# The end of a two-layer graph kernel: row sums as one-column products, the last products in halves and in two banks

## Chip, cores and metric

The kernel runs on one core of one Trainium2 chip. The metric is the device time of one execution in microseconds (us).

## The reference, cut to what matters

```python
# x: (32, 256, 256), adj: (256, 256), all float32; weights (256, 256), bias (256,)
def _L0(x, adj, weight, bias):                       # first layer
    y = einsum('nm,bmd->bnd', adj, x)
    return einsum('bnd,do->bno', y, weight) + bias
def _L1(x, adj, Wq, Wk, Wv):                         # second layer
    q, k, v = x @ Wq.T, x @ Wk.T, x @ Wv.T
    rel = einsum('bnd,bmd->bnm', q, k)
    rel = adj.T[None] * rel
    rel = rel / norm(rel, axis=2, keepdims=True)     # each row by its own length
    return einsum('bnm,bmd->bnd', rel, v)
x = layernorm(x + _L0(x, adj, weight, bias))
x = layernorm(x + _L1(x, adj, Wq, Wk, Wv))
```

## The kernel before, in words

There are B = 32 batches of 256 rows by 256 columns. A tile holds one batch as 128 partitions by two halves of 256 columns (t = 0 and 1), and most tiles exist three times (RING = 3), so that batch b uses slot b mod 3. Every matrix product is made of float32 values split in two parts: a high part, cut to fp32r by ScalarE (`x1T_hi`, `g_hi`, `v_hi`, `s_hi`), and the rest, which VectorE or GpSimd subtracts (`x1T_lo`, `g_lo`, `v_lo`, `s_lo`). A full product (`product`) is two halves of six matmuls: high by high, high by low, low by high, two of each.

For each batch the work runs through these stages. `y_product` and `h_product` are the first layer. `residual_1`, `statistics_1`, `variance_1`, `std_1`, `scale_and_shift_1` and `layernorm_1` give x1, the first layer's result, with `shift1` as the last small value that `layernorm_1` waits for. `x1_transpose` turns x1, `g_product` and `v_product` follow from it, and `rel_product` gives the scores in the bank `ps_rel`. `weigh` multiplies them by the adjacency into s. `square` squares s, `fold_squares` adds the two halves of the squares to `fold`, which is split in a high and a low part (`fold_hi`, `fold_lo`), and `sum_squares` multiplies these by a matrix of ones on TensorE, so that every partition of `ps_ssq` holds all row sums. `pick_sums` takes each partition's own from the diagonal on VectorE, `row_norm` is its root and `invert_norm` one over that. `o_product` multiplies s by v. `residual_2` scales by the inverse norm and adds x1, and `statistics_2`, `variance_2`, `std_2`, `scale_2`, `shift_2` and `layernorm_2` (on GpSimd) give the result x2, which SyncE stores.

The order on every engine is written out by hand. The steady part is a loop of `step` functions, in which five batches are under way; each engine runs its own `step` and the engines meet in semaphores. After the loop stands a tail, again by hand, for the batches that are still under way: 28, 29, 30 and 31 (B-4 to B-1). In the tail, TensorE runs the second half of o(29) only after rel(30), the row sums of 29 and the transposes of 31 (`o_product_halves` with `while_layernorm_and_split_run`). Then come g(31), v(31), rel(31), o(30), the row sums of 30, o(31) into the bank `ps_h`, and the row sums of 31. For the last batch VectorE makes `s_l` and both folding steps; at the very end VectorE normalises half 0 of x2(31) and ScalarE half 1, and the two halves are stored by SyncE's and ScalarE's queues.

A number in brackets after a stage is the batch: o(31) is the last product of batch 31.

Of the kernel before, what the change touches and what calls it, by code (L numbers as in the profile page):

```python
# [36 lines left out]
def gnn_two_layers(nc, x, adj, w, bias, wq, wk, wv, out):  # L37
# [26 lines left out]
    with ExitStack() as ctx:  # L64
# [21 lines left out]
        ones = sb("ones", [P, N], F32R)  # L86
        adj_w = sb("adj_w", [P, T, N])
# [38 lines left out]
        def o_bank(b):  # L126

            return ps_h if b.last else ps_o

# [26 lines left out]
        last_s_l_ready, last_fold_ready, last_fold_l_ready = sem("last_s_l_ready"), sem("last_fold_ready"), sem("last_fold_l_ready")  # L156
# [60 lines left out]
        def _(pe):  # L217
# [51 lines left out]
            def x1_transpose(b):  # L269
                if b.bank_reused:  # L270
                    pe.wait_ge(x1T_l_ready, b.b)
                pe.wait_ge(x1_ready, b.b + 1)
                transposed(ps_x1T, x1[b.slot]).then_inc(x1T_done, 1)
# [27 lines left out]
            def sum_squares(b):  # L301
# [4 lines left out]
                if b.last:  # L306
                    pe.wait_ge(last_fold_l_ready, 1)
                else:
                    pe.wait_ge(fold_l_ready, b.b + 1)
# [3 lines left out]
            def await_s_lo(b):  # L313
                if b.last:
                    pe.wait_ge(last_s_l_ready, 1)
                else:
                    pe.wait_ge(s_l_ready, b.b + 1)

            def o_product(b):

                if b.last:
                    pe.wait_ge(r_ready, B)
                elif b.bank_reused:
# [3 lines left out]
                product(o_bank(b), s_h[b.slot], s_l[b.slot], v_h[b.slot], v_l[b.slot],  # L327
                        await_stat_lo=lambda: await_s_lo(b)).then_inc(o_done, 1)

            def o_product_halves(b, between):  # L330

                operands = (ps_o, s_h[b.slot], s_l[b.slot], v_h[b.slot], v_l[b.slot])
                pe.wait_ge(r2_halves, 2 * b.b)
                pe.wait_ge(v_l_ready, b.b + 1)
                pe.wait_ge(s_h_ready, b.b + 1)
                product_half(0, *operands, await_stat_lo=lambda: await_s_lo(b))
                between()
                product_half(1, *operands).then_inc(o_done, 1)
# [580 lines left out]
```

## Time and profile before

| what | value |
|---|---|
| median of 3 runs | 326.13 us (325.89 to 326.72) |
| the profiled execution, whole | 325.53 us |
| its span, first to last instruction | 323.7 us |
| mean granted TensorE clock | 0.988 |
| TensorE matmul / weight load busy | 96% / 95% |
| VectorE busy | 80% |
| ScalarE / GpSimd busy | 61% / 63% |

All times in the rows are microseconds from the start of the span, so that 1.8 us of the whole execution lie around it. TensorE is full until it runs out of batches; its last matmul starts at 315.26 us, and what follows up to 323.7 us is the other engines' work for the last two batches and their stores.

### The profile page before, as it was taken

What the parts mean: (1) busy time and instruction counts of PE and PEld (TensorE: products, weight loads), DVE (VectorE), ACT (ScalarE), POOL (GpSimd) and SP (SyncE); (2) the same over time, 40 slices, a digit from 0 to 9 for tenths busy, and PEclk for the clock granted to TensorE, in tenths of its full rate; (3) what the DMA queues carried; (4) which work ended last, traced back from release to release, by engine and by line L of the source; (5) the groups of instructions that cost most, each with busy time, mean ns of one, the idle gap of its engine ahead of it and who ended that gap; (6) DMA issues with size and microseconds to landing.
All of it is one profiled execution on the core that took longest, in us unless ns stands there. A gap on an engine that the chain in (4) does not pass through costs nothing. (4 is left out here: it accounts for less than half of the span.)

```text
span 323.7 us, 8008 instructions
## 1 busy us (share of the span) xinstructions
PE 310.2 (96%) x2533; PEld 306.4 (95%) x2533; DVE 259.5 (80%) x813; ACT 198.3 (61%) x425; POOL 203.4 (63%) x226
## 2 busy tenths in 40 slices
PE   8699999999999999999999999999999999999990
PEld 7699999999999999999999999999999999999980
DVE  2476878888987787798778779977877998788795
ACT  3466566666576666666666666766666676665741
POOL 3616556667667666775676677567667766665542
PEclk9799999999999999999999999999999999999997
DMA  6500102110121210111121101112110111200003
GB/s 152 204 34 0 35 3 65 67 34 34 65 67 66 68 65 32 33 65 65 65 65 65 39 25 65 65 65 65 65 52 27 51 65 65 65 34 32 34 20 110
DMA packets 10576, 18.56 MB, mean 57 GB/s; under 512 B 1152, under 2 KB 2176, under 8 KB 10560
## 3 DMA queue, kind: packets, MB, share of 16 engines
q1 hardware_dynamic: 10192, 17.83, 16.2%
q0 software_dynamic: 80, 0.26, 0.8%
q10 hardware_dynamic: 288, 0.26, 0.2%
q8 instruction: 9, 0.15, 0.2%
q14 instruction: 7, 0.06, 0.1%
HBM read 9.96 MB, written 8.39 MB: 57 GB/s over the span
## 5 line engine op out<-in xcount | busy, mean ns | idle before, releaser
L812 POOL TENSOR_TENSOR x_l<-x_in,x_h 128x512 fp32r<-128x512 f32 x32 | 41.7, 1302 | 76.1 <-ACT x_h L416 76.1
L640 DVE CUSTOM_DVE_ANT_0 ssq_diag<-ps_ssq,ident 128x128 f32<-128x128 f32 x64 | 16.0, 288 | 39.6 <-PE ps_ssq L311 39.6
L818 POOL TENSOR_TENSOR xb<-x_in,bias_in 128x512 f32<-128x512 f32 x32 | 41.3, 1290 | 8.5 <-DMA bias_in<-in_L_gnn_bias_dram 3.8
L436 ACT ACTIVATE x<-r,shift,rstd 128x256 f32<-128x256 f32 x64 | 35.0, 595 | 18.5 <-DVE shift L607 17.5
L835 POOL TENSOR_TENSOR s_l<-s,s_h 128x512 fp32r<-128x512 f32 x31 | 40.3, 1299 | 9.2 <-ACT s_h L463 7.0
L828 POOL TENSOR_SCALAR x<-r,rstd,shift 128x256 f32<-128x256 f32 x62 | 34.7, 569 | 6.2 <-DVE shift L677 6.1
L451 ACT CAST gT_h<-ps_g 128x512 fp32r<-128x512 f32 x32 | 18.8, 587 | 30.2 <-PE ps_g L232 30.2
L463 ACT CAST s_h<-s 128x512 fp32r<-128x512 f32 x32 | 19.9, 621 | 26.0 <-DVE s L634 26.0
L849 POOL TENSOR_TENSOR fold_l<-fold,fold_h 128x256 fp32r<-128x256 f32 x31 | 22.9, 737 | 16.1 <-ACT fold_h L476 16.1
L422 ACT CAST yT_h<-ps_y 128x512 fp32r<-128x512 f32 x32 | 18.7, 585 | 20.7 <-PE ps_y L232 20.5
L224 PE MATMUL ps_rel<-gT_h,x1T_h 128*128 128x256 f32 x128 | 28.2, 302 | 0.0
L655 DVE SCALAR_TENSOR_TENSOR r<-ps_o,inv_norm,x 128x256 f32<-128x256 f32 x62 | 26.8, 474 | 0.0
L224 PE MATMUL ps_y<-adjT_h,x_h 128*128 128x256 f32 x128 | 26.4, 288 | 0.3 <-ACT adjT_h L510 0.3
L228 PE MATMUL ps_y<-adjT_l,x_h 128*128 128x256 f32 x128 | 26.3, 287 | 0.2 <-DVE adjT_l L577 0.2
L224 PE MATMUL ps_h<-w_h,yT_h 128*128 128x256 f32 x128 | 26.1, 286 | 0.0
L232 PE MATMUL ps_h<-w_h,yT_l 128*128 128x256 f32 x128 | 26.1, 286 | 0.0
L228 PE MATMUL ps_g<-x1T_l,a_h 128*128 128x256 f32 x128 | 25.9, 284 | 0.2 <-DVE x1T_l L577 0.2
L228 PE MATMUL ps_h<-w_l,yT_h 128*128 128x256 f32 x128 | 26.0, 285 | 0.0
L232 PE MATMUL ps_y<-adjT_h,x_l 128*128 128x256 f32 x128 | 26.0, 285 | 0.0
L224 PE MATMUL ps_g<-x1T_h,a_h 128*128 128x256 f32 x128 | 25.9, 283 | 0.1
L228 PE MATMUL ps_v<-wvT_l,x1T_h 128*128 128x256 f32 x128 | 25.8, 283 | 0.0
L224 PE MATMUL ps_v<-wvT_h,x1T_h 128*128 128x256 f32 x128 | 25.8, 283 | 0.0
(106 smaller groups left out, 1019.8 us busy)
## 6 DMA issues: line engine op xcount, KB each, us to landing
x_in<-in_x_dram SPq DMA_DIRECT2D x32, 256.0 KB, 2.6
out_dram<-x SPq DMA_DIRECT2D x31, 256.0 KB, 2.0
w_in<-in_L_gnn_weight_dram SPq DMA_DIRECT2D x1, 256.0 KB, 3.4
bias_in<-in_L_gnn_bias_dram POOLq DMA_DIRECT2D x1, 256.0 KB, 8.4
wv_in<-in_L_gnn_Wv_dram SPq DMA_DIRECT2D x1, 256.0 KB, 8.6
wq_in<-in_L_gnn_Wq_dram SPq DMA_DIRECT2D x1, 256.0 KB, 8.1
wk_in<-in_L_gnn_Wk_dram SPq DMA_DIRECT2D x1, 256.0 KB, 9.0
adj_in<-in_adj_dram ACTq DMA_DIRECT2D x1, 128.0 KB, 2.4
```

Source lines behind the costliest of these rows:

```text
L224: nc.tensor.matmul(result[:, j], stat_h[:, c, cut], mov_h[:, c], start=(c == 0), stop=False)
L228: nc.tensor.matmul(result[:, j], stat_h[:, c, cut], mov_l[:, c], start=False, stop=False)
L232: last = nc.tensor.matmul(result[:, j], stat_l[:, c, cut], mov_h[:, c], start=False, stop=(c == 1))
L436: last = nc.scalar.activation(x1[b.slot][:, t], r[b.slot][:, t], ACT.Identity, bias=shift1[b.slot][:, t:t + 1], scale=rstd1[b.slot][:, t:t ...
L451: nc.scalar.copy(gT_h[b.slot][:], ps_g[:]).then_inc(gT_h_ready, 1)
L463: nc.scalar.copy(s_h[b.slot][:], s[b.slot][:]).then_inc(s_h_ready, 1)
L655: nc.vector.scalar_tensor_tensor(r2[b.slot][:, t], o_bank(b)[:, t], inv_norm[b.slot][:, t:t + 1], x1[b.slot][:, t], ALU.mult, ALU.add).the ...
L812: nc.gpsimd.tensor_tensor(x_l[b.slot][:], x_in[b.slot][:], x_h[b.slot][:].bitcast(F32), ALU.subtract).then_inc(x_l_ready, 1)
L818: nc.gpsimd.tensor_tensor(xb[b.slot][:], x_in[b.slot][:], bias_in[:], ALU.add).then_inc(xb_ready, 1)
L828: nc.gpsimd.tensor_scalar(x2[b.slot][:, t], r2[b.slot][:, t], rstd2[b.slot][:, t:t + 1], shift2[b.slot][:, t:t + 1], ALU.mult, ALU.add).th ...
L835: nc.gpsimd.tensor_tensor(s_l[b.slot][:], s[b.slot][:], s_h[b.slot][:].bitcast(F32), ALU.subtract).then_inc(s_l_ready, 1)
L849: nc.gpsimd.tensor_tensor(fold_l[b.slot][:], fold[b.slot][:], fold_h[b.slot][:].bitcast(F32), ALU.subtract).then_inc(fold_l_ready, 1)
```

## The change

Everything is in the tail, except one memset for a column of ones. Step by step:

- x1(31): ScalarE normalises half 0 and GpSimd half 1. VectorE computes `shift1` of 31 before `g_lo(30)`, and ScalarE does half 0 before `v_hi(30)`.
- o(29) is one whole product again, ahead of the transposes of 31; rel(30) comes behind these.
- rel(31) goes half by half into two banks (`ps_rel`, `ps_g`), each half with its own semaphore. VectorE weighs the two halves apart, ScalarE casts and squares each, VectorE takes each half's low part.
- The row sums of 30 and 31 are matmuls of another kind (`row_sums`): the stationary operand is a 128x128 block of plain float32 squares, the moving one is the column of ones, and the result is one column, [128 rows, 1], which stands already where `row_norm` needs it. There is no fp32r split, no `fold_l`, and no `pick_sums` for these two batches. For 30 the sum is taken of `fold` (2 matmuls), for 31 of the two halves of the squares (4 matmuls). Both stand ahead of the products of 31.
- o(30) and o(31) each write their halves to two banks, and each half is announced (`o_0_done`), so that `residual_2` can begin with half 0.
- `shift_2(31)` is gone; GpSimd, behind `layernorm_2(30)`, normalises half 1 of x2(31), which ScalarE did.

```diff
         ones = sb("ones", [P, N], F32R)
+        one_col = sb("one_col", [P, 1])
...
+            def row_sums(result, squares):
+                for t in range(T):
+                    for c, part in enumerate(squares):
+                        last = nc.tensor.matmul(result[:, t:t + 1], part[:, t * P:(t + 1) * P], one_col[:],
+                                                start=(c == 0), stop=(c == len(squares) - 1))
+                last.then_inc(sum_done, 1)
...
-            def while_layernorm_and_split_run():
-                rel_product(batch(B - 2))
-                sum_squares(batch(B - 3))
-                x1_transpose(batch(B - 1))
-            o_product_halves(batch(B - 3), while_layernorm_and_split_run)
+            o_product(batch(B - 3))
+            sum_squares(batch(B - 3))
+            x1_transpose(batch(B - 1))
+            rel_product(batch(B - 2))
             g_product(batch(B - 1))
             v_product(batch(B - 1))
-            rel_product(batch(B - 1))
-            o_product(batch(B - 2))
-            sum_squares(batch(B - 2))
-            o_product(batch(B - 1))
-            sum_squares(batch(B - 1))
+            product_half(0, ps_rel, *rel, await_mov_lo=lambda: pe.wait_ge(gT_l_ready, B)).then_inc(last_rel_0_done, 1)
+            product_half(1, ps_g, *rel).then_inc(rel_done, 1)
...
+            product_half(0, ps_x1T, *weighed, await_stat_lo=lambda: pe.wait_ge(s_l_ready, B - 1)).then_inc(o_0_done, 1)
...
+            pe.wait_ge(fold_ready, B - 1)
+            row_sums(ps_ssq[:, 0, 0:T], (fold[(B - 2) % RING],))
+            product_half(1, ps_o, *weighed).then_inc(o_done, 1)
+            pe.wait_ge(norm_ready, B - 1)
+            pe.wait_ge(sq_ready, B + 1)
+            row_sums(ps_ssq[:, 1, 0:T], (s_sq[last.slot][:, 0], s_sq[last.slot][:, 1]))
...
+            product_half(0, ps_h, *weighed, await_stat_lo=lambda: pe.wait_ge(last_s_l_halves, 2)).then_inc(o_0_done, 1)
+            product_half(1, ps_y, *weighed).then_inc(o_done, 1)
...
+            act.wait_ge(last_s_0_ready, 1)
+            act.wait_ge(o_done, B - RING)
+            nc.scalar.copy(s_h[last.slot][:, 0], s[last.slot][:, 0]).then_inc(last_s_h_0_ready, 1)
+            nc.scalar.activation(s_sq[last.slot][:, 0], s[last.slot][:, 0], ACT.Square).then_inc(sq_ready, 1)
+            act.wait_ge(s_ready, B)
+            nc.scalar.copy(s_h[last.slot][:, 1], s[last.slot][:, 1]).then_inc(s_h_ready, 1)
+            nc.scalar.activation(s_sq[last.slot][:, 1], s[last.slot][:, 1], ACT.Square).then_inc(sq_ready, 1)
+            row_norm_of_column(batch(B - 2), ps_ssq[:, 0, 0:T])
+            row_norm_of_column(batch(B - 1), ps_ssq[:, 1, 0:T])
             std_2(batch(B - 2))
             std_2(batch(B - 1))
-            nc.scalar.activation(x2[last.slot][:, 1], r2[last.slot][:, 1], ACT.Identity,
-                                 bias=shift2[last.slot][:, 1:2], scale=rstd2[last.slot][:, 1:2]).then_inc(last_x2_1_ready, 1)
...
+                if not b_next:
+                    pool.wait_ge(shift1_ready, B)
+                    pool.wait_ge(r2_halves, 2 * (B - 1 - RING) + 2)
+                    last = batch(B - 1)
+                    nc.gpsimd.tensor_scalar(x1[last.slot][:, 1], r[last.slot][:, 1], rstd1[last.slot][:, 1:2],
+                                            shift1[last.slot][:, 1:2], ALU.mult, ALU.add).then_inc(last_x1_1_ready, 1)
...
-            fold_lo(batch(B - 2))
...
+            pool.wait_ge(rstd2_ready, B)
+            pool.wait_ge(stored[last.slot], 16 * last.uses)
+            nc.gpsimd.tensor_scalar(x2[last.slot][:, 1], r2[last.slot][:, 1], mv2[last.slot][:, 1, 0:1],
+                                    rstd2[last.slot][:, 1:2], ALU.subtract, ALU.mult).then_inc(last_x2_1_ready, 1)
```

The first place is TensorE's end, from the second half of o(30) on. In a row, the names are result<-moving,stationary and the shape is the result's; `x2` means two matmuls. Before:

```order
L224 MATMUL ps_o<-v_h,s_h 128x256 x2
L228 MATMUL ps_o<-v_l,s_h 128x256 x2
L232 MATMUL ps_o<-v_h,s_l 128x256 x2
L310 MATMUL ps_ssq<-fold_h,ones 128x256
L311 MATMUL ps_ssq<-fold_l,ones 128x256
L224 MATMUL ps_h<-v_h,s_h 128x256 x2
L228 MATMUL ps_h<-v_l,s_h 128x256 x2
L232 MATMUL ps_h<-v_h,s_l 128x256 x2
```

After:

```order
L320 MATMUL ps_ssq<-one_col,fold 128x1 x2
L228 MATMUL ps_o<-v_h,s_h 128x256 x2
L232 MATMUL ps_o<-v_l,s_h 128x256 x2
L236 MATMUL ps_o<-v_h,s_l 128x256 x2
L320 MATMUL ps_ssq<-one_col,s_sq 128x1 x4
L228 MATMUL ps_h<-v_h,s_h 128x256 x2
L232 MATMUL ps_h<-v_l,s_h 128x256 x2
L236 MATMUL ps_h<-v_h,s_l 128x256 x2
L228 MATMUL ps_y<-v_h,s_h 128x256 x2
```

The sums of 30 moved in front of the second half of o(30), those of 31 in front of o(31), where they stood behind it (another L310 and L311 as the last two matmuls of the program); and the second half of o(31) goes to `ps_y`.

The second place is VectorE's end. Before, from the inverse norm of 30 on, with what each instruction waits for in brackets:

```order
L646 RECIPROCAL inv_norm<-norm 128x2 [waits norm_ready]
L673 RECIPROCAL rstd<-std 128x2 [waits std2_ready]
L655 SCALAR_TENSOR_TENSOR r<-ps_o,inv_norm,x 128x256 [waits x2_halves,inv_norm_ready,o_done]
L655 SCALAR_TENSOR_TENSOR r<-ps_o,inv_norm,x 128x256
L640 ISA ssq_diag,ssq<-ps_ssq,ident 128x128 [waits sum_done]
L640 ISA ssq 128x1
L640 ISA ssq_diag,ssq<-ps_ssq,ident 128x128
L640 ISA ssq 128x1
L677 SCALAR_TENSOR_TENSOR shift<-mv,rstd 128x2 [waits rstd2_ready]
L660 BN_STATS st<-r 128x6 [waits r2_halves]
```

After, from the first half of the low part of s(31) on:

```order
L809 TENSOR_TENSOR s_l<-s,s_h 128x256 [waits last_s_h_0_ready,o_done]
L812 TENSOR_TENSOR s_l<-s,s_h 128x256 [waits s_h_ready]
L665 RECIPROCAL inv_norm<-norm 128x2 [waits norm_ready]
L668 SCALAR_TENSOR_TENSOR r<-ps_x1T,inv_norm,x 128x256 [waits inv_norm_ready,o_0_done,x2_halves]
L668 SCALAR_TENSOR_TENSOR r<-ps_o,inv_norm,x 128x256 [waits o_done]
L682 BN_STATS st<-r 128x6 [waits r2_halves]
L665 RECIPROCAL inv_norm<-norm 128x2 [waits norm_ready]
L682 BN_STATS st<-r 128x6 [waits r2_halves]
L668 SCALAR_TENSOR_TENSOR r<-ps_h,inv_norm,x 128x256 [waits inv_norm_ready,o_0_done,x2_halves]
```

The picking of the sums is gone from between the residual of 30 and its statistics, and the first half of the residual of 31 waits for half a product.

## Rows read from the trace of the kernel before

**Rows 1.** The chain that ended last: start us, us, what.

```profile
317.17 0.44 DVE r L655 x2
...
319.99 0.60 ACT x L568
```

**Rows 2.** Timeline, last two store issues; then DMA issues with KB each, us to landing.

```profile
320.62 0.37 ACTq L571 DMA_DIRECT2D out_dram<-x  x1
320.92 0.43 SPq L211 DMA_DIRECT2D out_dram<-x  x1
...
out_dram<-x ACTq DMA_DIRECT2D x1, 128.0 KB, 2.3
out_dram<-x SPq DMA_DIRECT2D x1, 128.0 KB, 2.4
```

**Rows 3.** Timeline, TensorE: start us, us, engine line op out<-in xcount [idle before <-releaser].

```profile
302.75 0.40 PE L224 MATMUL ps_o<-v_h,s_h 128*128 128x256 f32 x2
...
305.15 0.60 PE L243 MATMUL ps_x1T<-ident,x 128*128 128x128 f32 x4
...
306.52 0.47 PE L224 MATMUL ps_g<-x1T_h,a_h 128*128 128x256 f32 x2
...
309.88 0.40 PE L224 MATMUL ps_rel<-gT_h,x1T_h 128*128 128x256 f32 x2
...
313.02 0.47 PE L224 MATMUL ps_h<-v_h,s_h 128*128 128x256 f32 x2
...
314.56 0.40 PE L232 MATMUL ps_h<-v_h,s_l 128*128 128x256 f32 x2
...
315.26 0.28 PE L311 MATMUL ps_ssq<-fold_l,ones 128*128 128x256 f32 x1
```

**Rows 4.** Timeline, VectorE.

```profile
302.92 0.40 DVE L677 SCALAR_TENSOR_TENSOR shift<-mv,rstd 128x2 f32<-128x2 f32 x1
...
312.90 0.78 DVE L577 TENSOR_TENSOR s_l<-s,s_h 128x512 fp32r<-128x512 f32 x1 [0.26 <-ACT s_h L463]
...
315.88 0.28 DVE L640 CUSTOM_DVE_ANT_0 ssq_diag<-ps_ssq,ident 128x128 f32<-128x128 f32 x1
...
316.70 0.15 DVE L646 RECIPROCAL inv_norm<-norm 128x2 f32<-128x2 f32 x1
...
317.09 0.86 DVE L655 SCALAR_TENSOR_TENSOR r<-ps_h,inv_norm,x 128x256 f32<-128x256 f32 x2
```

**Rows 5.** Timeline, ScalarE and then GpSimd.

```profile
303.64 1.10 ACT L436 ACTIVATE x<-r,shift,rstd 128x256 f32<-128x256 f32 x2
...
316.41 0.20 ACT L480 ACTIVATE norm<-ssq 128x2 f32<-128x2 f32 x1 [1.65 <-DVE ssq L640]
...
302.56 0.74 POOL L849 TENSOR_TENSOR fold_l<-fold,fold_h 128x256 fp32r<-128x256 f32 x1 [0.52 <-ACT fold_h L476]
...
312.59 1.78 POOL L828 TENSOR_SCALAR x<-r,rstd,shift 128x256 f32<-128x256 f32 x2 [2.24 <-DVE shift L677]
...
319.32 1.20 POOL L828 TENSOR_SCALAR x<-r,rstd,shift 128x256 f32<-128x256 f32 x2 [1.68 <-DVE shift L677]
```

**Rows 6.** Groups by line and shape: busy us, mean ns; idle before.

```profile
L634 DVE TENSOR_TENSOR s<-ps_rel,adj_w 128x512 f32<-128x512 f32 x32 | 21.6, 676 | 1.8 <-PE ps_rel L232 1.5
L476 ACT CAST fold_h<-fold 128x256 fp32r<-128x256 f32 x32 | 13.0, 407 | 1.8 <-DVE fold L776 0.7
L828 POOL TENSOR_SCALAR x<-r,rstd,shift 128x256 f32<-128x256 f32 x62 | 34.7, 569 | 6.2 <-DVE shift L677 6.1
L354 PE MATMUL ps_o<-ones 128*128 128x256 f32 x14 | 3.4, 427 | 1.2 <-DVE ones L704 1.2
L310 PEld LDWEIGHTS ps_ssq<-fold_h,ones 128*128 128x128 f32 x32 | 6.1, 192 | 0.3 <-issue 0.3
```

**Rows 7.** Busy time in windows: A:B us, PE (count) PEld DVE ACT POOL, PEclk, DMA, GB/s.

```profile
310.00:315.00 5.00, 4.94 (x39) 4.50 (x37) 4.52 (x19) 2.63 (x7) 2.13 (x3) 1.00 0.00 2
319.00:320.00 1.00, 0.00 (x0) 0.00 (x0) 0.65 (x7) 0.31 (x2) 0.68 (x2) 0.84 0.19 70
```

More of the change, by code:

```diff
@@ L272, in x1_transpose @@
                 pe.wait_ge(x1_ready, b.b + 1)
+                if b.last:
+                    pe.wait_ge(last_x1_1_ready, 1)
                 transposed(ps_x1T, x1[b.slot]).then_inc(x1T_done, 1)
@@ L326, in o_product @@
                 pe.wait_ge(s_h_ready, b.b + 1)
[L327 to L338, printed above, removed]
+                product(ps_o, s_h[b.slot], s_l[b.slot], v_h[b.slot], v_l[b.slot],
+                        await_stat_lo=lambda: pe.wait_ge(s_l_ready, b.b + 1)).then_inc(o_done, 1)
             def step(b0, b1, b2, b3):
@@ L434, in layernorm_1 @@
                     act.wait_ge(r2_halves, 2 * (b.b - RING) + 2)
-                for t in range(T):
+                for t in range(1 if b.last else T):
                     last = nc.scalar.activation(x1[b.slot][:, t], r[b.slot][:, t], ACT.Identity,
@@ L500, in step, with row_norm_of_column @@
                 std_1(b0)
-                v_hi(b1)
-                layernorm_1(b0)
+                if b0.last:
+                    layernorm_1(b0)
+                    v_hi(b1)
+                else:
+                    v_hi(b1)
+                    layernorm_1(b0)
+            def row_norm_of_column(b, column):
+                act.wait_ge(sum_done, b.b + 1)
+                nc.scalar.activation(norm[b.slot][:], column, ACT.Sqrt).then_inc(norm_ready, 1)
             act.dma_start(adj_in[:, 1], adj_v[:, 1]).then_inc(adj_loaded, 16)
@@ L698, in step @@
                 variance_1(b0)
-                g_lo(b1)
-                if b4:
+                if b0.last:
                     shift_2(b4)
-                scale_and_shift_1(b0)
+                    scale_and_shift_1(b0)
+                    g_lo(b1)
+                else:
+                    g_lo(b1)
+                    if b4:
+                        shift_2(b4)
+                    scale_and_shift_1(b0)
             nc.vector.memset(ones[:].bitcast(F32), 1.0).then_inc(ones_ready, 1)
             nc.vector.memset(eps[:], EPS).then_inc(eps_ready, 1)
+            nc.vector.memset(one_col[:], 1.0).then_inc(one_col_ready, 1)
             dve.wait_ge(adjT_h_ready, 1)
@@ L778, in _ @@
-            pick_sums(batch(B - 2))
-            dve.wait_ge(fold_h_ready, B)
-            dve.wait_ge(sum_done, B - RING)
-            lo_part(fold_l[last.slot], fold[last.slot], fold_h[last.slot]).then_inc(last_fold_l_ready, 1)
-            invert_norm(batch(B - 2))
-            scale_2(batch(B - 3))
-            residual_2(batch(B - 2))
-            pick_sums(batch(B - 1))
-            shift_2(batch(B - 3))
+            dve.wait_ge(sq_ready, B - RING)
+            dve.wait_ge(s_l_ready, B - RING)
@@ new lines, in _ @@
+            dve.wait_ge(last_rel_0_done, 1)
+            nc.vector.tensor_tensor(s[last.slot][:, 0], ps_rel[:, 0], adj_w[:, 0], ALU.mult).then_inc(last_s_0_ready, 1)
+            v_lo(batch(B - 1))
+            scale_2(batch(B - 3))
+            dve.wait_ge(rel_done, B)
+            nc.vector.tensor_tensor(s[last.slot][:, 1], ps_g[:, 1], adj_w[:, 1], ALU.mult).then_inc(s_ready, 1)
+            shift_2(batch(B - 3))
+            dve.wait_ge(o_done, B - RING)
+            dve.wait_ge(last_s_h_0_ready, 1)
@@ L787, in _ @@
+            dve.wait_ge(o_0_done, 1)
+            dve.wait_ge(inv_norm_ready, B - 1)
+            residual_2_half(batch(B - 2), 0)
+            dve.wait_ge(o_done, B - 1)
+            residual_2_half(batch(B - 2), 1)
             statistics_2_half(batch(B - 2), 0)
```

118 lines of the change are left out of this document (61 added, 57 removed).

## The prediction

> **What bounds the kernel now.** I read the profile's page first: TensorE is full to its last matmul, so a change in the tail alone can win only in two ways, by letting TensorE reach its last product earlier, or by shortening what stands behind it. The chain of waits [rows 1] begins with VectorE's residual of batch 31 at 317.17 and goes through statistics and root to ScalarE's x2 half at 319.99 us. Behind it stand the last stores [rows 2]: issued at 320.62 (landing 2.3 later) and at 320.92 (2.4 later), which is 323.3 us; the span ends 0.4 us after that. SyncE's issue is the later one. The timelines then show three stretches.
>
> Front: the transposes of 31 start at 305.15, g(31) at 306.52, rel(31) at 309.88 [rows 3]. From the start of rel(31) to that of o(31) at 313.02 there are 26 matmuls in 3.14 us, 0.121 each; so a full product is 1.45 us and a half 0.72. Ahead of g(31) TensorE stands partly idle, since it waits for x1(31), whose two halves ScalarE makes one behind the other, 303.64 to 304.74 [rows 5].
>
> Middle: o(31) starts its last pair at 314.56 and is done at 314.96. The row sums follow at 315.26, then the picking at 315.88, the root at 316.41, the inverse at 316.70, and only then the residual, at 317.09, both halves in 0.86 us [rows 3 to 5]. So the finished product lies unused for 2.1 us. The second half of the residual starts at about 317.5.
>
> End: from there to SyncE's last issue are 3.4 us.
>
> **The change, part by part.** *Front.* `shift_2(27)` sits on VectorE from 302.92 to 303.32, which is just the end of GpSimd's `fold_l`, 302.56 to 303.30 [rows 4, 5]. The row shows a two-number instruction taking 0.40 us. Moved ahead, it is through before 302.56; but then `shift1(31)` meets the same `fold_l` and ends at about 303.32. Before, ScalarE started on x1 at 303.64; now at 303.35, with one half (0.60), while GpSimd does the other in 0.57 [rows 6]: x1(31) is there at 303.95 in place of 304.74. TensorE meanwhile does all of o(29), from 302.75 [rows 3], and the two row-sum matmuls: 302.75 + 1.45 + 0.24 = 304.43 for the transposes, 0.72 earlier. They end 0.60 later; a cast of 0.6 and a low part of 0.68 [rows 6] put x1T_l at 306.4. rel(30), now behind the transposes, covers that: 304.79 to 306.3 (with 0.08 of restart). g(31) needs its low operand at 306.55. Margin 0.15 us. g and v take 2.9 us, so rel(31) starts at 309.2, **0.7 us earlier**. Its own late operand, gT_l, is there at about 309.3 and needed at 309.45: again 0.15 of margin. If both covers fail by a few tenths, that much of the 0.7 is lost.
>
> The Trainium skill ("SBUF — State Buffer", section "Who interferes with whom") says that a VectorE instruction with two SBUF inputs and a GpSimd instruction that reads SBUF exclude each other, whoever comes first. By that, the trace agrees: 0.40 us, where the reciprocal of as many numbers takes 0.15 [rows 4]. It speaks against this change, which puts three more things on that port: `s_l` in halves, and a half of x1 and of x2 on GpSimd. What it would cost is the second rival below, worked out from rows.
>
> *Middle.* rel(31) takes 309.2 to 310.65; the first half of o(30) to 311.4. The squares of 30 must be folded by then: s(30), its cast on ScalarE, GpSimd's `s_l` (1.3) and `fold` (0.74) give 311.1, in time. Then come two one-column products of plain float32. The trace has no such product. Lower bound: the four transposes, 128-column matmuls of float32 data, take 0.60 together, and a single matmul 0.28 in full [rows 3], so they stand (0.60 - 0.28) / 3 = 0.11 apart. Upper bound from rows: a warm-up matmul which takes 0.43 in full [rows 6], nothing overlapped. I take 0.30: float32 that is multiplied is at least dearer than one that is moved, and a weight load alone is 0.19 [rows 6]. So 0.6 for two, and the second half of o(30) ends at 312.7. The four sums of 31 wait for both squares and for the root of 30. rel(31) is done at 310.8; VectorE is then busy with v_l(31), weighs half 1 at 311.5 to 311.9; ScalarE casts it and squares it, 0.41 each [rows 6], until 312.7, and takes the root of 30, 0.2 [rows 5], until 312.9. Four products, 1.2, from 312.95: 314.15. Then o(31): 1.45, restart 0.08, completion 0.16: done at 315.85. That is 0.9 us *later* than before. But the inverse norm is ready by 314.7, and the whole string of picking and root behind the product is gone. The low parts `s_l`, until about 313.1, no longer stop TensorE.
>
> VectorE's own queue: s_l done 313.1, residual of 30 (0.86), its statistics and the inverse to about 315.0, first half of the residual of 31 (its half product is done at 315.1), aggregates, statistics: 316.0. So VectorE and TensorE meet: the second half of the residual starts at 316.0 in place of 317.5. **1.5 us earlier.** If the columns cost only 0.11, VectorE alone gives 315.6; at 0.43, the formula 313.8 + 6 x 0.43 gives 316.4 (from 0.44 per column on, all six are on the path).
>
> *End.* From that start: residual 0.45, two small instructions of batch 30 and the statistics 0.6, aggregates 0.25, root 0.3 and hop, reciprocal 0.17 and hop: 1.9 us. Then GpSimd, which is just through with x2(30) (0.8 to 1.9 after the start), does half 1 of x2(31), 0.57, with 0.1 for the meeting with VectorE's half (two halves take 1.20 in such a meeting instead of 2 x 0.57) [rows 5]. ScalarE issues the store at 2.7. SyncE must first issue the store of 30 (x2(30) done at 1.9) and issues the other half at 2.35 to 2.4; both land at most 2.4 later. Last issue: 2.7 in place of 3.4. **0.7 us.** `shift_2(31)` and the wait of ScalarE for it, 0.2, are in that; GpSimd's 0.57 for ScalarE's 0.60 changes nothing.
>
> The first 0.7 us of the front is inside the 1.5, not beside it. Sum: 1.5 + 0.7 = 2.2 us. On the profiled execution's own time, 325.53, of which the span is 323.7, that is a span of 321.5 and 323.3 us; the median of the runs shown is 0.6 above that execution, so **323.9 us** for the median. The memset of one column stands at the start behind that of `ones`, which TensorE waits for [rows 6]; VectorE's next instruction waits for ScalarE's first cast, and even uncovered such a small instruction is 0.15.
>
> **Rivals.**
>
> 1. *TensorE's clock falls.* The granted clock is 1.00 (2.4 GHz) in 310 to 315 us and 0.84 as a mean over 319 to 320 [rows 7], so it fell to 1.2 GHz in that microsecond, with the engine idle since 315.5. One-column products and short waits (0.3 us before the sums of 31) leave it less busy. Against it: no idle time before the end is longer than 0.5 us. Price: o(31) at the pace of the 14 first matmuls (3.35 us, 0.22 apart, against 0.121) is 1.2 us more: 325.1.
>
> 2. *The shared port and the thin margins.* `x2(28)` took 1.78 us for two halves where 2 x 0.57 is usual, while VectorE had its `s_l`, 0.78 instead of 0.68, in it [rows 4, 5]. If GpSimd gets in between the two `s_l` halves, VectorE is 0.57 later at 313.1, of which 0.2 reach the residual; if it is in turn held by VectorE's x2 half, 0.3 more; and a front that is 0.3 late adds at most that. 0.7 together: 324.6.
>
> 3. *Dear columns: the side of slower.* With c us for a one-column product, the residual's second half starts at 313.8 + 6c. The gain of the end, 0.7, counts too, so it is even when 313.8 + 6c = 318.2, at c = 0.73. If a plain float32 product costs as much as two of the slow first matmuls in full, 2 x 0.43, c is 0.86 and the start 319.0: 0.8 us worse than before, 326.9; 1.0 us worse is reached at c = 0.9. Against it: float32 transposes at 0.11, and the slowest group of matmuls in the trace at 0.43. The Trainium skill ("FP8 and Floating Point Precision", "TensorE Precision Notes") says that true FP32 is four passes through the array. By that, as an estimate, four passes that each pay a load of 0.19 give c = 0.77 and a residual at 318.4: no gain, 326.3; at 0.11 a pass, c is 0.44 and the forecast's upper end stands. No row here shows which.
>
> 4. *The change does not do what it says:* what ends last is not this chain but the stores, which cannot come sooner since they queue behind each other. Against it: the three last stores (256, 128, 128 KB) are issued within 0.4 us both before and after, and landed in the 2.0 to 2.4 us that every one takes. Then 326.1.
>
> **How the numbers follow.** Forecast 0.70 (its own range 323.3 to 324.5: c from 0.11 to 0.43 gives 0.4 either way, the end 0.2). Rival 2 0.12, rival 1 0.05, rival 3 0.08 (half of it even, half slower, with 327.1 as its time at c = 0.9), rival 4 0.05. A measurement here can tell 0.3%, 1.0 us, from no change, so faster means below 325.15. Faster: 0.70 + 0.12 + half of rival 1, 0.84 in all; slower: half of rival 3, 0.04; within 0.3%: 0.12. The range that leaves out no more than 2 in 10: on the upper side it takes in rivals 2 and 1, to 325.1; below, 0.6 under the cheap end of the forecast for what I may have priced too high in the end, 322.8.
>
> **What would show it.** Right: TensorE's transposes of 31 near 304.4 and rel(31) near 309.2; columns of 0.1 to 0.43 each; the second residual half near 316.0 and the stores issued 2.7 behind it; a span of 321.5. Wrong in the front: an idle time in g(31) or rel(31) for x1T_l or gT_l. Wrong in the middle: columns above 0.44 with TensorE as releaser of the last residual, or VectorE's residual of 30 well behind 313.1. Wrong in the end: GpSimd's x2 half longer than 0.7, or a lower granted clock in o(31).

## The result, and the profile after

| | changed kernel | kernel before | ratio, with its 95% interval |
|---|---|---|---|
| first measurement, medians of 4 runs each | 322.65 us (322.38 to 324.56) | 326.43 us (325.89 to 327.12) | 0.9887 [0.9851, 0.9923] |
| second measurement (`e1_after_again`), medians of 6 and 29 runs | 324.61 us (324.19 to 325.02) | 327.39 us (326.18 to 328.83) | 0.9913 [0.9893, 0.9933] |

The kernel became faster, as forecast. The first median lies 1.25 us below the predicted 323.9 and 0.15 us below the range (322.8 to 325.1). The profiled execution took 322.38 us with a span of 320.4, where the forecast said 321.5.

The page of the changed kernel shows TensorE's share as it was, 97%. What changed is where the tail's rows stand. First TensorE, columns as in [rows 3]:

```profile
302.00 0.40 PE L228 MATMUL ps_o<-v_h,s_h 128*128 128x256 f32 x2
...
303.67 0.60 PE L247 MATMUL ps_x1T<-ident,x 128*128 128x128 f32 x4
...
305.54 0.40 PE L228 MATMUL ps_g<-x1T_h,a_h 128*128 128x256 f32 x2
...
308.44 0.40 PE L228 MATMUL ps_rel<-gT_h,x1T_h 128*128 128x256 f32 x2
...
310.59 0.50 PE L320 MATMUL ps_ssq<-one_col,fold 128*128 128x1 f32 x4
...
310.96 0.48 PE L228 MATMUL ps_o<-v_h,s_h 128*128 128x256 f32 x2
...
312.07 1.02 PE L320 MATMUL ps_ssq<-one_col,s_sq 128*128 128x1 f32 x8 [0.16 <-ACT norm L522]
...
312.95 0.48 PE L228 MATMUL ps_h<-v_h,s_h 128*128 128x256 f32 x2
...
313.52 0.40 PE L236 MATMUL ps_h<-v_h,s_l 128*128 128x256 f32 x2
...
314.23 0.40 PE L236 MATMUL ps_y<-v_h,s_l 128*128 128x256 f32 x2
```

Read such rows from a mark that the change doesn't touch: the start of o(29), 302.75 in [rows 3] and 302.00 here. From it, the transposes of 31 start after 1.67 us in place of 2.40, g(31) after 3.54 (3.77), rel(31) after 6.44 (7.13). The columns of 30 hold TensorE for 310.96 - 310.59 = 0.37 us and those of 31 for 312.95 - 312.07 = 0.88. Each of the 6 products written has two records, so the trace shows 4 and 8.

VectorE, as in [rows 4]; the picking of the sums has no row here any more:

```profile
302.24 0.32 DVE L626 SCALAR_TENSOR_TENSOR shift<-mv,rstd 128x2 f32<-128x2 f32 x1
...
311.09 0.39 DVE L699 SCALAR_TENSOR_TENSOR shift<-mv,rstd 128x2 f32<-128x2 f32 x1
...
314.01 0.48 DVE L668 SCALAR_TENSOR_TENSOR r<-ps_h,inv_norm,x 128x256 f32<-128x256 f32 x1
314.41 0.24 DVE L691 BATCH_NORM_AGGREGATE mv<-st 128x2 f32<-128x6 f32 x2
314.56 0.40 DVE L682 BATCH_NORM_STATS2 st<-r 128x6 f32<-128x256 f32 x1
314.87 0.47 DVE L668 SCALAR_TENSOR_TENSOR r<-ps_y,inv_norm,x 128x256 f32<-128x256 f32 x1
...
316.79 0.41 DVE L842 TENSOR_SCALAR x<-r,mv,rstd 128x256 f32<-128x256 f32 x1
```

The first half of the last residual starts 0.09 after TensorE is done with the first half of o(31), 313.92. The second half starts at 314.87, with VectorE busy up to it and TensorE done at 314.63: the two engines meet, VectorE 0.24 behind. Then GpSimd, as in [rows 5], and the stores, as in [rows 2]:

```profile
302.67 0.56 POOL L901 TENSOR_SCALAR x<-r,rstd,shift 128x256 f32<-128x256 f32 x1
...
316.86 1.36 POOL L941 TENSOR_SCALAR x<-r,mv,rstd 128x256 f32<-128x256 f32 x1
...
317.23 0.41 SPq L215 DMA_DIRECT2D out_dram<-x  x1
318.25 0.36 ACTq L590 DMA_DIRECT2D out_dram<-x  x1
...
out_dram<-x SPq DMA_DIRECT2D x1, 128.0 KB, 2.0
out_dram<-x ACTq DMA_DIRECT2D x1, 128.0 KB, 1.7
```

GpSimd's half of x1(31) costs 0.56, as [rows 6] say. Its half of x2(31) costs 1.36, and ScalarE's store waits for it. That store lands in 1.7 us, where the last one of [rows 2] took 2.4.

Last, the windows, as in [rows 7]. TensorE is less full at the end, and its clock stayed at 2.4 GHz until it was done:

```profile
310.00:315.00 5.00, 4.47 (x37) 4.09 (x35) 4.81 (x18) 2.17 (x8) 2.92 (x5) 1.00 0.28 105
314.00:316.00 2.00, 0.63 (x6) 0.42 (x4) 1.92 (x9) 0.29 (x1) 0.29 (x1) 1.00 0.29 110
```

**Where the 3.3 us between the two spans went.** Cut each span at two marks: the start of the transposes of x1(0), and that of o(29).

| profiled execution | transposes of x1(0) start | from there to o(29) | from o(29) to the end |
|---|---|---|---|
| before | 19.44 | 283.31 | 20.95 |
| changed | 18.79 | 283.21 | 18.40 |
| difference | -0.65 | -0.10 | -2.55 |

So 2.55 us are the tail's, and 0.65 came before the first batch's transposes. The experiments show what that 0.65 is.

### The profile page after: what moved, and what is told of

The parts are those of the page before. It is cut to its first block, busy times and chain, and to the rows that moved or that the text cites. A ratio compares the mean times of both kernels' runs of the same rounds, so it can differ in the third digit from the quotient of the medians.

```text
span 320.4 us, 8010 instructions
## 1 busy us (share of the span) xinstructions
PE 309.6 (97%) x2541; PEld 306.3 (96%) x2541; DVE 258.6 (81%) x805; ACT 196.8 (61%) x423; POOL 204.4 (64%) x227
## 4 chain that ended last, share of the span: by engine, by line
PE 83%; issue 7%; POOL 5%; DMA 2%; ACT 1%; POOLq 1%; SPq 1%; ACTq 0%
PE ps_x1T L247 5%; PE ps_y L228 4%; PE ps_y L232 4%; PE ps_g L232 4%; PE ps_g L228 4%; PE ps_g L236 4%; PE ps_y L236 4%; PE ps_h L236 4%; PE ps_h L232 4%; PE ps_h L228 4%; PE ps_v L228 4%; PE ps_v L236 4%; PE ps_v L232 4%; PE ps_o L232 4%; PE ps_o L236 4%
## 5 line engine op out<-in xcount | busy, mean ns | idle before, releaser
L659 DVE CUSTOM_DVE_ANT_0 ssq_diag<-ps_ssq,ident 128x128 f32<-128x128 f32 x60 | 15.1, 289 | 39.3 <-PE ps_ssq L314 39.3
L888 POOL TENSOR_TENSOR fold_l<-fold,fold_h 128x256 fp32r<-128x256 f32 x30 | 22.2, 740 | 15.5 <-ACT fold_h L488 15.5
L236 PE MATMUL ps_v<-wvT_h,x1T_l 128*128 128x256 f32 x128 | 25.8, 283 | 0.0
```

Source lines behind the costliest of these rows:

```text
L236: last = nc.tensor.matmul(result[:, j], stat_l[:, c, cut], mov_h[:, c], start=False, stop=(c == 1))
L888: nc.gpsimd.tensor_tensor(fold_l[b.slot][:], fold[b.slot][:], fold_h[b.slot][:].bitcast(F32), ALU.subtract).then_inc(fold_l_ready, 1)
```

## The experiments

All are measured against the kernel before on the same chip: the medians and ratios are given with each, and the tail (from the start of o(29) to the end of the span) of the profiled execution. The middle third of the table above was 283.1 to 283.4 us in every one of them. Two executions with the same tail agree in it to 0.04 us (18.40 and 18.36 for the changed kernel, 20.95 and 20.99 for the kernel before and the one that only adds a memset). So tails can be compared to about 0.1 us, though each is read from a single execution.

**The changed kernel once more**, without an edit.

> The changed kernel once more, unaltered. Theory A (the gain is 2.5 us of the tail and the rest of the measured 3.8 us is what the first loads happen to take): 0.992 to 0.993 of before. Theory B (the whole 3.8 us belongs to the change): 0.988 to 0.989. In its trace I read the start of o(29) against that of before: under A it scatters by several tenths between executions of one kernel, under B it is 0.75 us earlier each time.

324.61 us, 0.9913 [0.9893, 0.9933], which holds theory A's value and leaves out theory B's. Its tail is 18.36, against 18.40 at first. But the span is 323.2 in place of 320.4. In both kernels' traces TensorE's transposes of the weight `wv_in` wait for that weight's load, and this is where executions come apart. First the changed kernel's first execution, then this one: the row of the transposes, and the busy time of a window behind it (columns as in [rows 7]).

```profile
10.66 0.68 PE L247 MATMUL ps_v<-ident,wv_in 128*128 128x128 f32 x4 [2.83 <-DMA wv_in<-in_L_gnn_Wv_dram]
...
12.00:16.00 4.00, 4.00 (x26) 4.00 (x26) 3.37 (x5) 2.37 (x5) 3.50 (x4) 0.68 0.37 132
```

```profile
12.43 1.12 PE L247 MATMUL ps_v<-ident,wv_in 128*128 128x128 f32 x4 [4.63 <-DMA wv_in<-in_L_gnn_Wv_dram]
...
12.00:16.00 4.00, 3.57 (x17) 3.57 (x18) 1.60 (x1) 2.66 (x5) 3.58 (x4) 0.50 0.37 132
```

The same code went on 1.8 us later. From there to the transposes of x1(0) it took 9.06 us in place of 8.13, with the granted clock at 0.50 (1.2 GHz) in the window where it was 0.68 before. So these transposes stand at 21.49 in place of 18.79: 2.7 us, of which 1.8 are the load's and 0.9 came with the lower clock.

**Only the column of ones and its memset.**

```diff
+        one_col = sb("one_col", [P, 1])
...
+            nc.vector.memset(one_col[:], 1.0).then_inc(one_col_ready, 1)
```

> Before, with the column of ones and its memset and nothing else, so that all later tiles stand 32 bytes further on. Theory A: no difference, 0.998 to 1.002. Theory B2 (the moved addresses make the first loads land sooner): 0.997 to 0.998, 0.65 to 0.75 us less, with the first layer's first transposes near 10.7 us instead of 11.3.

327.36 us, 0.9983 [0.9961, 1.0005]; tail 20.99, x1(0) at 21.68. The shifted addresses and the memset leave the tail as it was. In the whole time nothing can be told: the interval holds no change and also theory B2's 0.7 us.

**Only the front**: x1(31) on two engines, o(29) whole and ahead of the transposes, rel(30) behind them, and the orders of VectorE and ScalarE that belong to it (on ScalarE the cast of g(31) comes ahead of that of s(30); on VectorE the scores of 30 are weighed later). The rest of the tail as before. The cut shows TensorE's part.

```diff
-            o_product_halves(batch(B - 3), while_layernorm_and_split_run)
+            o_product(batch(B - 3))
+            sum_squares(batch(B - 3))
+            x1_transpose(batch(B - 1))
+            rel_product(batch(B - 2))
```

> Before, with the front part alone: x1(31) shared by ScalarE and GpSimd, shift1 first, o(29) whole and ahead of the transposes, rel(30) behind them, and VectorE's and ScalarE's order to match; the middle and the end as before. From the two traces, rel(31) starts 7.13 us after o(29) before and 6.44 after. If nothing behind it waits longer for others, the gain is those 0.7 us (0.998). Rival: s(30), its cast and GpSimd's low part come later in this order, so that o(31) is held by VectorE's queue as before and 0.3 us or less is left.

328.67 us, 1.0025 [1.0004, 1.0045]; tail 22.27, 1.3 *longer*, which neither the expectation (0.7 shorter) nor its rival (0.3 or less) had. The front itself works: rel(31) starts 6.46 after o(29), as in the changed kernel. The loss comes behind it. Timeline of this kernel (columns as in [rows 3]), in order of time, of ScalarE twice, VectorE and TensorE:

```profile
313.46 0.41 ACT L478 CAST fold_h<-fold 128x256 fp32r<-128x256 f32 x1 [1.58 <-POOL fold L853]
313.78 0.58 ACT L459 CAST v_h<-ps_v 128x512 fp32r<-128x512 f32 x1
314.39 0.69 DVE L583 TENSOR_TENSOR v_l<-ps_v,v_h 128x512 fp32r<-128x512 f32 x1 [2.17 <-ACT v_h L459]
...
316.48 0.48 PE L225 MATMUL ps_h<-v_h,s_h 128*128 128x256 f32 x2 [1.17 <-ACT s_h L465]
```

ScalarE waits 1.58 us for GpSimd's `fold` of 30, with the cast of v(31) queued behind it; VectorE waits 2.17 for that cast, and o(31) starts 1.17 late. The changed kernel has no such cast, since it sums the squares of 30 as columns. So the columns of 30 are probably also what makes the earlier front usable; no run has just the front and these.

**The same front, with v(31)'s cast ahead of that of `fold`.**

```diff
+            v_hi(batch(B - 1))
             fold_hi(batch(B - 2))
-            v_hi(batch(B - 1))
```

> The front alone once more, on the kernel before, but with ScalarE's cast of fold(30) behind its cast of v(31). In the front-only run this cast waited 1.6 us for GpSimd's fold and held v(31), VectorE's v_l(31), the scores of 31 and o(31) behind it. Theory: the front's 0.7 us is real but only a middle without the fold string can use it. Then this order gives back the 1.3 us that the front-only run lost, and o(31) is held by the low part of fold(30) (ready about 9.7 us after the start of o(29), product of ones 0.3) instead: o(31) starts 10.1 to 10.2 after o(29) against 10.27 before, tail 20.8 (before 20.95). Rival (the front is wrong in itself): the tail stays over 21.5.

327.01 us, 0.9984 [0.996, 1.0009]; tail 20.80. One line gives back 1.47 us, as expected. What is left of the front's 0.7 is 0.15: o(31) starts 10.11 after o(29) (before: 10.27), since TensorE still waits for the folds ahead of it.

```profile
313.90 0.36 PE L313 MATMUL ps_ssq<-fold_h,ones 128*128 128x256 f32 x1 [0.30 <-POOL fold_l L860]
314.21 0.40 PE L225 MATMUL ps_h<-v_h,s_h 128*128 128x256 f32 x2
```

**Only the columns of 31**: its row sums ahead of o(31), nothing else changed.

```diff
-            o_product(batch(B - 1))
-            sum_squares(batch(B - 1))
+            row_sums(ps_y[:, 0, 0:T], (last_sq[:, 0], last_sq[:, 1]))
+            o_product(batch(B - 1))
```

> Before, with only the row sums of 31 made as four one-column products (into ps_y) ahead of o(31); its folding and picking on VectorE and ScalarE left out. The squares of 31 are ready 0.4 us after TensorE comes to them, four products take 0.88 at the measured 0.22 each, so o(31) ends 1.0 us later than before, but the residual of 31 starts at about 315.9 instead of 317.1: 1.2 us less, 0.996. Rival (columns matter little, VectorE's queue is what ends last): 0.5 us less or under.

326.88 us, 0.9976 [0.9956, 0.9996]; tail 20.12, 0.83 shorter, between the expected 1.2 and the rival's 0.5. TensorE waits 0.39 for the squares, does the columns in 0.88, and so finishes o(31) later than before; the residual nevertheless starts 13.45 after o(29) in place of 14.34:

```profile
316.37 1.02 PE L318 MATMUL ps_y<-one_col,s_sq 128*128 128x1 f32 x8 [0.39 <-ACT s_sq L480]
...
317.25 0.48 PE L226 MATMUL ps_h<-v_h,s_h 128*128 128x256 f32 x2
...
319.03 0.86 DVE L668 SCALAR_TENSOR_TENSOR r<-ps_h,inv_norm,x 128x256 f32<-128x256 f32 x2
```

**The changed kernel without the early start of halves**: every half is weighed and added only when the whole product is done.

```diff
-            dve.wait_ge(o_0_done, 2)
+            dve.wait_ge(o_done, B)
```

(likewise for o(30) and for rel(31))

> The changed kernel, but VectorE takes up the scores of 31 only when both halves of rel(31) are done, and each residual of 30 and 31 only when both halves of its product are. Nothing else differs. By the changed kernel's trace the scores come 0.28 us later and with them the squares and columns; the first half of the last residual starts 12.95 us after o(29) instead of 12.01, the second, behind aggregates and statistics, 13.8 instead of 12.87. Expected 0.9 us over the changed kernel in the tail (19.3). If the halves are worth nothing because VectorE is busy anyway: 0.3 or less.

325.96 us, 0.997 [0.9945, 0.9995]; tail 19.54, 1.14 longer than the changed kernel's (expected 0.9):

```profile
317.89 0.48 DVE L668 SCALAR_TENSOR_TENSOR r<-ps_h,inv_norm,x 128x256 f32<-128x256 f32 x1 [0.64 <-PE ps_y L236]
...
318.76 0.47 DVE L668 SCALAR_TENSOR_TENSOR r<-ps_y,inv_norm,x 128x256 f32<-128x256 f32 x1
```

The second half of the residual starts 14.00 after o(29) in place of 12.87, and that is the whole loss. o(31) starts 0.42 later (11.37 after o(29) in place of 10.95), and VectorE then waits 0.64 for the half that it doesn't need yet.

**Three times as many columns**: each column product of 30 and 31 is done three times, each time written anew, so that the sums stay what they are: 12 more products.

```diff
-                for t in range(T):
+                for t in range(T * 3):
+                    t = t % T
```

> The changed kernel with each one-column product made three times over (12 more matmuls of this kind: 4 for batch 30, 8 for batch 31). At 0.19 to 0.22 each, the four of 30 go into the 0.4 us in which TensorE waits for the root of 30 and 0.35 behind it, the eight of 31 are in full on the path: 1.8 plus 0.35, about 2.1 us over the changed kernel. At the 0.30 that I had assumed it would be 3.2 us.

328.15 us, 1.0043 [1.002, 1.0065]; tail 21.76, 3.36 longer, where 2.1 was expected. 12 products for 31 take 2.6 us, 0.217 each, so the price per column is the same in long rows. With these and the 4 more of 30, o(31) starts 2.30 us later (13.25 after o(29) in place of 10.95). The windows tell the rest:

```profile
312.00:314.00 2.00, 2.00 (x20) 2.00 (x19) 1.56 (x5) 0.17 (x1) 1.07 (x2) 1.00 0.38 141
314.00:316.00 2.00, 2.00 (x16) 2.00 (x17) 0.33 (x2) 0.17 (x1) 0.00 (x0) 0.82 0.32 121
316.00:318.00 2.00, 2.00 (x11) 1.91 (x9) 1.11 (x5) 0.29 (x1) 0.00 (x0) 0.50 0.00 0
```

TensorE counts as busy without a gap, yet the granted clock goes from 1.00 to 0.50, 2.4 to 1.2 GHz, at the end of the 24 records of one column each. o(31) runs at that pace: 2.91 us from its start to its end, in place of 1.68. These 1.23 us and the 2.30, less the 0.24 by which VectorE was behind TensorE, are the loss to within 0.1. With 8 records, in the changed kernel, the clock stayed at 1.00.

**Half 1 of x2(31) on other engines, or in another form.** GpSimd's 1.36 us was the one number at the end that stood far from its forecast. In the first variant VectorE does both halves, in the second ScalarE does half 1 as before, with `shift_2(31)`; in the third it stays on GpSimd but is written as a multiply and an add, again with `shift_2(31)`:

```diff
-            nc.gpsimd.tensor_scalar(x2[last.slot][:, 1], r2[last.slot][:, 1], mv2[last.slot][:, 1, 0:1],
-                                    rstd2[last.slot][:, 1:2], ALU.subtract, ALU.mult).then_inc(last_x2_1_ready, 1)
+            nc.gpsimd.tensor_scalar(x2[last.slot][:, 1], r2[last.slot][:, 1], rstd2[last.slot][:, 1:2],
+                                    shift2[last.slot][:, 1:2], ALU.mult, ALU.add).then_inc(last_x2_1_ready, 1)
```

> The changed kernel with both halves of x2(31) on VectorE, one behind the other, nothing on GpSimd. In the changed kernel's trace VectorE's half took 0.41 and ended at 317.20, GpSimd's 1.36 and ended at 318.22. Here half 1 should end at 317.55, so ScalarE's store is issued 0.65 us sooner; SyncE's at 317.23 plus nothing. Expected 0.4 to 0.7 us under the changed kernel. Rival (the end is set by the stores' landing, not by their issue): no difference.

> The changed kernel with half 1 of x2(31) back on ScalarE, with shift_2(31) on VectorE ahead of it, as before. ScalarE's half takes 0.60 and starts 0.2 later than GpSimd's did, so it ends at about 317.6: 0.6 us before GpSimd's. Expected 0.4 to 0.6 us under the changed kernel. If my prediction's price for GpSimd (0.57 plus 0.1) had been right, it would be equal or 0.1 us over.

> The changed kernel with half 1 of x2(31) still on GpSimd, but as multiply and add with shift_2(31), the form of all its other halves, which take 0.57. If the form subtract-multiply is what takes 1.36, this half takes 0.57 (0.9 with a meeting with VectorE) and starts 0.2 later: 0.3 to 0.6 us under the changed kernel. If it is the meeting with VectorE on the shared port that makes 1.36 of 0.57, it takes 1.3 again and the time is 0.2 us over.

| half 1 of x2(31) by | median us, ratio | store issued by ScalarE, after o(29) | issue to end | tail |
|---|---|---|---|---|
| GpSimd, subtract and multiply (changed; median of the second measurement, tail of the first) | 324.61, 0.9913 [0.9893, 0.9933] | 16.25 | 2.15 | 18.40 |
| VectorE | 323.89, 0.9912 [0.9885, 0.9939] | 15.56 | 2.50 | 18.06 |
| ScalarE | 324.03, 0.9891 [0.9857, 0.9926] | 15.67 | 2.38 | 18.05 |
| GpSimd, multiply and add | 324.27, 0.9907 [0.9875, 0.9939] | 15.73 | 2.25 | 17.98 |

The whole runs can't tell the four apart. The tails tell the changed kernel from the three others, but not these from each other. GpSimd in the other form:

```profile
319.67 0.65 POOL L941 TENSOR_SCALAR x<-r,rstd,shift 128x256 f32<-128x256 f32 x1 [0.25 <-DVE shift L699]
```

0.65 in place of 1.36, for the same bytes and beside the same VectorE instruction. So the form costs it, not the meeting. VectorE takes 0.41 for the subtraction form. Each variant issues the store 0.5 to 0.7 earlier, but gains only 0.34 to 0.42, less than the 0.4 to 0.7 and 0.4 to 0.6 expected of the first two. In all three the last two stores stand 0.3 to 0.4 us apart in place of 1.0, and the last one takes 1.9 to 2.0 us to land in place of 1.7. That the one makes the other is likely, but no run changes the distance alone.

**The forms one by one.** Behind its last work GpSimd writes six more 128x256 tiles to scratch, from the same r2 and the same two numbers: multiply-add, subtract-multiply, multiply-subtract, add-multiply, subtract-add, multiply-add.

```diff
+                    (ALU.mult, ALU.add, mean, scale), (ALU.subtract, ALU.mult, mean, scale),
+                    (ALU.mult, ALU.subtract, mean, scale), (ALU.add, ALU.mult, mean, scale),
+                    (ALU.subtract, ALU.add, mean, scale), (ALU.mult, ALU.add, mean, scale))):
+                nc.gpsimd.tensor_scalar(probe[:, k], r2[last.slot][:, 1], by, then, first, second)
```

> The changed kernel, and behind GpSimd's half of x2(31) six more instructions of 128x256 on GpSimd, one after the other into a scratch tile, all with the same two per-partition operands (mean and 1/std), which differ in the pair of operations: multiply-add, subtract-multiply, multiply-subtract, add-multiply, subtract-add, multiply-add. They run when VectorE is idle, so no port is shared. If the pair decides: multiply-add 0.57, subtract-multiply 1.3 to 1.4. If the meeting with VectorE made the 1.36: all 0.57. The time of the whole says nothing (up to 5 us of extra work at the end).

One execution, 326.73 us. The group in the trace (ns, shortest, median, longest), and two instructions, multiply-add and subtract-multiply:

```profile
L949 POOL TENSOR_SCALAR probe<-r,mv,rstd x6: 548/885/1227, 318.9 to 323.7; 128x256 f32<-128x256 f32 x6
...
318.94 0.55 POOL L949 TENSOR_SCALAR probe<-r,mv,rstd 128x256 f32<-128x256 f32 x1
...
319.48 1.22 POOL L949 TENSOR_SCALAR probe<-r,mv,rstd 128x256 f32<-128x256 f32 x1
```

In order they take 0.55, 1.22, 1.22, 0.55, 1.23 and 0.55 us. VectorE is idle meanwhile. Each of the three forms with a subtraction costs 1.22, whether it comes first or second, and those without one cost 0.55.

**A better version.** It draws on what stands above: ScalarE does half 1 of x2(31); the root of 30 goes ahead of ScalarE's last cast; and the columns of 31 begin with the squares of half 0, into `ps_rel` and `ps_v`, while those of half 1 are still being made.

```diff
-            row_sums(ps_ssq[:, 1, 0:T], (s_sq[last.slot][:, 0], s_sq[last.slot][:, 1]))
+            last_sums = ps_rel[:, 0, 0:1], ps_v[:, 0, 0:1]
+            for c in range(T):
+                pe.wait_ge(sq_ready, B + c)
+                for t in range(T):
+                    final = nc.tensor.matmul(last_sums[t], s_sq[last.slot][:, c, t * P:(t + 1) * P], one_col[:],
+                                             start=(c == 0), stop=(c == 1))
```

> A version with three edits on the changed kernel: half 1 of x2(31) on ScalarE with shift_2(31); the root of 30 ahead of the last cast on ScalarE and its inverse ahead of VectorE's low parts; the column sums of 31 in two banks of their own, those of the first half of the squares made before the second half is there. In the changed kernel's trace VectorE stood idle 0.15 us before the residual of 30 and TensorE 0.3 us before the columns. Expected: o(31) starts 0.4 us sooner (10.55 after o(29) instead of 10.95), the last residual 0.2 to 0.25 sooner (12.65), held by VectorE's queue; the tail 17.8 against 18.40 of the changed kernel and 18.05 of the run with only the first edit. Rival (TensorE sets the last residual): 0.4 sooner, 17.6.

324.15 us (321.97 to 324.58) against 327.21, 0.9889 [0.9856, 0.9922]. That interval overlaps the changed kernel's, so that only the tail shows it to be better: 17.63, which is 0.77 shorter than the changed kernel's and 3.32 shorter than before. TensorE starts the columns without a wait and o(31) at 10.57 after o(29), in place of 10.95; the second half of the residual follows at 12.54:

```profile
314.53 0.28 PE L421 MATMUL ps_rel<-one_col,s_sq 128*128 128x1 f32 x2
...
315.34 0.48 PE L228 MATMUL ps_h<-v_h,s_h 128*128 128x256 f32 x2
...
317.31 0.47 DVE L680 SCALAR_TENSOR_TENSOR r<-ps_y,inv_norm,x 128x256 f32<-128x256 f32 x1
```

The tail is nearer to the rival's 17.6 than to the expected 17.8, but not by the rival's cause: TensorE is done with the product at 317.01, 0.30 ahead of the second half of the residual, so VectorE's queue sets it.

## Why the prediction was right, and why its range was not

**The mechanism stands.** Each step as the prediction priced it, in us after the start of o(29):

| step | forecast | measured |
|---|---|---|
| transposes of 31 start | 1.68 | 1.67 |
| rel(31) starts | 6.45 | 6.44 |
| two columns of 30 | 0.60 | 0.37 |
| columns of 31 start | 10.20 | 10.07 |
| four columns of 31 | 1.20 | 0.88 |
| second half of the last residual starts | 13.25 | 12.87 |
| from there to the last issue | 2.7 | 3.38 |
| from the last issue to the end | 2.8 | 2.15 |
| tail | 18.75 | 18.40 |

The forecast's tail is 20.95 less the 2.2 of its sum. The front was right to 0.01 us, the thin margins for the low operands held, and VectorE and TensorE do meet at the last residual. One reading of the front is off, without effect on the sum: before the change TensorE did not wait for x1(31) ahead of g(31). x1(31) was there at 304.74, and TensorE's own order put the transposes at 305.15; it then waited for the casts and low parts behind them.

In gains, the forecast was 1.5 (residual) + 0.7 (from there to the last issue) + 0 (behind it). Measured were 1.86 + 0.06 + 0.63.

**Three terms were mis-sized.** *The column*, c = 0.30, measured 0.185 in two and 0.22 in four; so the residual starts 0.38 earlier than forecast. VectorE is all but the bound then, as the prediction says of cheap columns: its 315.6 for that case is 12.85 after o(29), and 12.87 was measured. Only ahead of its first half did VectorE still wait a little for TensorE: that half starts 0.46 after the start of the instruction before it, and 0.32 in the better version. *The end*, "0.7 us": it gave 0.06, 3.38 in place of the 3.44 before. The step that failed is "half 1 of x2(31), 0.57": the row of [rows 6] is a multiply and an add, and the diff's instruction is a subtraction and a multiplication, which costs 1.22 alone and 1.36 in the meeting with VectorE. The meeting itself, priced at 0.1, cost 0.1 (0.65 against 0.55 in the cheap form). *The landing* was taken as it had been, 2.4 and 0.4 behind; it was 1.7 and 0.45, with the last store 1.0 us behind the one before it in place of 0.3. The second and the third error, 0.68 too little and 0.65 too much, cancel almost exactly. That is luck, and it is why the sum looks better than its terms.

**The step that put the result outside the range** is the last, "the median of the runs shown is 0.6 above that execution". It takes the rest of the program as fixed but for a constant. In 14 profiled executions the transposes of x1(0) started anywhere from 18.79 to 22.36 us, with the same code up to there but for one memset, and the two of the changed kernel alone differ by 2.7. The wait for `wv_in` ended between 10.66 and 13.15, and from there to x1(0) it took 7.90 to 9.21 us, more where the clock stayed at 1.2 GHz for longer.

The 1.25 us between 323.9 and 322.65 are, to a few hundredths, 0.35 of the tail, 0.65 of the start, 0.10 of the middle and 0.33 of the median, which lay 0.27 above its profiled execution in place of 0.6, less 0.15 outside the span. The result missed the range by only 0.15, so that the start, the median or the tail's own error would each have made room for it. But with the second measurement's ratio the forecast's base of 326.13 gives 323.3, inside the range with the same tail: it is the scatter that decides on which side the result falls. The first measurement shows 3.8 us of gain, of which the tail explains 2.55; its interval, 2.5 to 4.9 us, just reaches that. The second, with more runs, gives 2.8 (2.2 to 3.5), and holds both 2.55 and the forecast's 2.2. A range of 2.3 us is narrow for the median of a few runs that itself moved by 2.0 us from one measurement to the next (the kernel before moved by 1.0): the width needed this scatter as a term, and the three runs shown, 325.89 to 326.72, did not span it. Whether the change also moves the start by a tenth or two stays open; no run here isolates it finer than the interval of the memset alone, -1.3 to +0.2 us.

**The rivals.** *The clock* did not fall in o(31). With the columns three times as many it did, and o(31) then took 1.23 us longer, just the 1.2 that this rival was priced at; with the change's own columns it stayed at 1.00. The argument against it, that no idle time is longer than 0.5 us, is not what kept it away: in that run the clock fell without any idle time of TensorE in the windows. *The shared port* shows in single rows: `shift_2(29)` took 0.39 us for two numbers, and GpSimd's four halves from 310.36 on took 2.66 together where 4 x 0.56 is 2.24; VectorE's `s_l` halves, 0.41, did not stretch, and the residual was not late. *Dear columns* are refuted. The Trainium skill ("FP8 and Floating Point Precision", "TensorE Precision Notes") counts four passes for true FP32. By the prediction's estimates from that, the column would have cost 0.44 to 0.77; the trace shows two records per product and 0.185 to 0.22 us. *The stores* do end last, as they did before, but they came sooner with the chain, and were not issued within 0.4 us as this rival assumed: the last stands 1.0 behind the one before. A part of that rival is true all the same: the x2 variants issue 0.5 to 0.7 us earlier and lose 0.1 to 0.35 of it again behind the issue.

**The parts don't add.** The front alone is worth 0.15 us at best, and -1.3 if ScalarE's order is left; the columns of 31 alone 0.83; the halves, taken away from the whole, 1.14. Front, columns and halves each free one engine and leave the next in its way, and together they give 2.55. The columns of 30, and with them the picking of its sums that falls away, were not run alone.

How this stands against whole runs: the change of the median by the ratio and its interval, and that of the tail, in us against the kernel before:

| kernel | by the ratio | tail |
|---|---|---|
| changed (second measurement) | -2.8 (-3.5 to -2.2) | -2.6 |
| memset alone | -0.6 (-1.3 to +0.2) | 0.0 |
| front alone | +0.8 (+0.1 to +1.5) | +1.3 |
| front, `fold` cast late | -0.5 (-1.3 to +0.3) | -0.2 |
| columns of 31 alone | -0.8 (-1.4 to -0.1) | -0.8 |
| no early halves | -1.0 (-1.8 to -0.2) | -1.4 |
| columns three times | +1.4 (+0.7 to +2.1) | +0.8 |
| better version | -3.6 (-4.7 to -2.6) | -3.3 |

Every tail lies in the interval of its runs.

## What to carry to other kernels

Price an instruction from a row of the same engine *and the same arithmetic*: two forms on the same tile differed by a factor of 2.2 on GpSimd. Before ending on a median, cut the trace at marks that the change leaves alone, compare the pieces, and give the scatter of the first loads its own term in the range. An early start somewhere is worth what its next cast or fold lets through, so look at who stands in the queue behind each wait before counting the gain.

## What the runs showed of the hardware

- GpSimd, 128x256 float32 with two numbers per partition: 0.55 us for multiply-add and add-multiply, 1.22 us for subtract-multiply, multiply-subtract and subtract-add. VectorE takes 0.41 for subtract-multiply.
- A product of a 128x128 block of plain float32 with one column takes two weight loads and two matmuls, and 0.185 to 0.22 us of TensorE.
- In one run, 24 such matmul records on end, 2.6 us, were followed by a granted clock of 0.50 although TensorE was busy all the time by the profile, and a product of 12 matmuls then took 2.91 us in place of 1.68. Behind 8 such records the clock stayed at 1.00.
- The last 128 KB store landed in 1.7 us when it was issued 1.0 us after the one before, in 1.9 to 2.0 when 0.3 to 0.4 us after, and in 2.4 in the kernel before, 0.3 us after.
- The load of the weight `wv_in` let TensorE go on between 10.66 and 13.15 us of the span from one execution to another, and x1(0)'s transposes came between 18.79 and 22.36; the 283 us behind the first batch repeat to 0.3.
